# Cross-attention with a mixture of experts: scores masked out of PSUM by VectorE in one max-min instruction, bias added in ScalarE's square

## The diff under test

The relu pass on ScalarE is taken out. Where the queries are copied from PSUM, ScalarE now multiplies them by the scale. VectorE reads the scores from PSUM in `scalar_tensor_tensor`: the maximum with `lowest` (minus the bias), then the minimum with `bound`, into `probs`. ScalarE's square adds the bias. `bound` is now the huge number minus the bias where the key is open and minus the bias where it is shut; it is built by two dependent instructions of 128x512 in place of two independent ones of 128x256. `lowest` is built once, ahead of the loop. TensorE's wait before it overwrites `sc` is now for the mask and not for the relu.

```diff
...
@@ -365,7 +366,7 @@
         def scores(i, c):
             at_least(pe, q_ready, 2 * i + c // 2 + 1)
             at_least(pe, k_ready, 2 * i + c // 2 + 1)
-            at_least(pe, positive, 8 * i + 2 * c)
+            at_least(pe, masked, 8 * i + 2 * c)
             for st in range(ST):
                 for h in range(4):
                     rows = slice(HEAD_DIM * h, HEAD_DIM * (h + 1))
...
@@ -524,24 +525,14 @@
         def queries_out(n, u):
             at_least(act, q_done, 2 * n + u + 1)
             at_least(act, scores_ready, 4 * (n - 1) + 2 * (u + 1))
-            copy(q_t[:, 2 * u:2 * u + 2, :],
-                 psum[:, (2, 0)[u], :].rearrange("p (c s) -> p c s", c=2)).then_inc(q_ready, 1)
-
-        def relu(i, c):
-
-            at_least(act, av_ready, 4 * i + c - 1)
-            at_least(act, scores_ready, 4 * i + c + 1)
-            for pair in range(2):
-                heads = slice(2 * pair, 2 * pair + 2)
-                nc.scalar.activation(probs[:, c % 2, heads, :, :].rearrange("p h t s -> p (h t s)"),
-                                     sc[:, heads, :].rearrange("p h s -> p (h s)"), ACT.Relu,
-                                     bias=nbias[:, 0:1], scale=scale).then_inc(positive, 1)
+            nc.scalar.activation(q_t[:, 2 * u:2 * u + 2, :], psum[:, (2, 0)[u], :].rearrange("p (c s) -> p c s", c=2), ACT.Copy,
+                                 scale=scale).then_inc(q_ready, 1)
 
         def square(i, c):
             for pair in range(2):
                 at_least(act, masked, 8 * i + 2 * c + pair + 1)
                 x = probs[:, c % 2, 2 * pair:2 * pair + 2, :, :].rearrange("p h t s -> p (h t s)")
-                nc.scalar.activation(x, x, ACT.Square).then_inc(probs_ready, 1)
+                nc.scalar.activation(x, x, ACT.Square, bias=nbias[:, 0:1]).then_inc(probs_ready, 1)
 
         def v_out(n, t):
             at_least(act, v_done, ST * n + t + 1)
...
@@ -576,14 +567,12 @@
 
         def body(i, back=True, more=True):
             j, n = i - 1, i + 1
-            relu(i, 0)
             if more:
                 context_high(n)
             square(i, 0)
             expert_high(nth_half(i))
             if more:
                 tokens_high(n, 0)
-            relu(i, 1)
             if more:
                 tokens_high(n, 1)
             square(i, 1)
...
@@ -593,7 +582,6 @@
             if not more:
                 act.wait_ge(q_done, 2 * B)
                 shared.tokens_high(act, 0, 0)
-            relu(i, 2)
             if back:
                 xn2t_out(j, 0)
                 xn2t_out(j, 1)
...
@@ -604,7 +592,6 @@
                 shared.tokens_high(act, 1, 1)
             if back:
                 gate_parts_out(j)
-            relu(i, 3)
             expert_high(nth_half(i) + 1)
             square(i, 3)
             if more:
...
@@ -708,8 +695,9 @@
             at_least(dve, mask_loaded, 16 * (i + 1))
             at_least(dve, masked, 8 * i)
             big = float(np.finfo(np.float32).max)
-            for t in range(ST):
-                nc.vector.tensor_scalar(bound[:, t, :], mask[:, t, :], -big, big, ALU.mult, ALU.add).then_inc(bound_ready, 1)
+            nc.vector.tensor_scalar(bound[:], mask[:], 0.0, big, ALU.is_equal, ALU.mult).then_inc(bound_begun, 1)
+            at_least(dve, bound_begun, i + 1)
+            nc.vector.tensor_scalar(bound[:], bound[:], nbias[:, 0:1], None, ALU.subtract).then_inc(bound_ready, ST)
 
         def keys_out(n, u):
             at_least(dve, k_done, 2 * n + u + 1)
...
@@ -718,12 +706,16 @@
                                   psum[:, 1, :].rearrange("p (c s) -> p c s", c=2)).then_inc(k_ready, 1)
 
         def apply_mask(i, c):
+
             at_least(dve, bound_ready, ST * (i + 1))
+            at_least(dve, av_ready, 4 * i + c - 1)
+            at_least(dve, scores_ready, 4 * i + c + 1)
             allowed = bound[:].rearrange("p (o t) s -> p o (t s)", o=1).to_broadcast([P, 2, ST * S])
             for pair in range(2):
-                at_least(dve, positive, 8 * i + 2 * c + pair + 1)
-                x = probs[:, c % 2, 2 * pair:2 * pair + 2, :, :].rearrange("p h t s -> p h (t s)")
-                nc.vector.tensor_tensor(x, x, allowed, ALU.min).then_inc(masked, 1)
+                heads = slice(2 * pair, 2 * pair + 2)
+                nc.vector.scalar_tensor_tensor(out=probs[:, c % 2, heads, :, :].rearrange("p h t s -> p h (t s)"),
+                                               in0=sc[:, heads, :], scalar=lowest[:, 0:1], in1=allowed,
+                                               op0=ALU.max, op1=ALU.min).then_inc(masked, 1)
 
         def divide(i, c):
 
...
@@ -792,6 +784,10 @@
         weight_low(3)
         moments1(1)
         normalise1(1)
+        dve.wait_ge(consts_loaded, 16 * 2)
+        nc.vector.tensor_scalar(lowest[:], nbias[:], -1.0, None, ALU.mult).then_inc(lowest_ready, 1)
+        dve.wait_ge(lowest_ready, 1)
+        dve.wait_ge(w_low, 4)
         make_bound(0)
         body(0, back=False)
         body(1)
...
```

More of the change, by code:

```diff
@@ L85, in stage_attend @@
                         "spacer", "eps"))
+    lowest = sb["lowest"]
     xn, xn_t, q_t, k_t, v_nat, probs, den, rec, o_all, o_t, x1, xn2, xn2_t, part, part_high, part_low = (
@@ L110, in stage_attend @@
                          "gate_ready", "o_high", "part_high_ready"))
-    positive, probs_ready = sem("positive"), sem("probs_ready")
+    probs_ready = sem("probs_ready")
     w_low, xn_low, stats1, var1, xn_ready, stats2, var2, xn2_ready, x1_ready, bound_ready = (
@@ L115, in stage_attend @@
                          "x1_ready", "bound_ready"))
-    k_ready, masked, den_ready, rec_ready, o_ready = (
-        sem(n) for n in ("k_ready", "masked", "den_ready", "rec_ready", "o_ready"))
+    k_ready, masked, den_ready, rec_ready, o_ready, bound_begun, lowest_ready = (
+        sem(n) for n in ("k_ready", "masked", "den_ready", "rec_ready", "o_ready", "bound_begun", "lowest_ready"))
     eps1, rstd1, eps2, rstd2, ctx_low, o_low, part_low_ready = (
@@ L473, in body @@
             else:
-                pe.wait_ge(positive, 8 * B)
+                pe.wait_ge(masked, 8 * B)
                 shared.up(pe, 0, 0, 0)
@@ L1626, in memory_map @@
            ("gate_parts", [P, S], F32), ("wg", [P, C, HEAD_DIM], F32), ("pick_expert", [P, E], F32), ("ident", [P, P], F32),
-           ("ones", [P, HEAD_DIM], F32), ("minus_half", [P, ST], F32), ("nbias_all", [P, 1], F32), ("stats", [P, 2, ST, 6], F32),
+           ("ones", [P, HEAD_DIM], F32), ("minus_half", [P, ST], F32), ("nbias_all", [P, 1], F32), ("lowest", [P, 1], F32), ("stats", [P, 2, ST, 6], F32),
            ("mean_var", [P, 2, ST, 2], F32), ("var_eps", [P, 2, ST], F32), ("rstd", [P, 2, ST], F32), ("spacer", [P, 2], F32),
```

## The computation

```python
def sparse_norm(scores, nbias):
    t = jax.nn.relu(scores + nbias[0])
    t = t * t
    return t / (t.sum(-1, keepdims=True) + IEPS)

rq = (iQ @ Wq.T).reshape(b, q, H, ADIM)
kv = (iK @ Wkv.T).reshape(b, s, 2, H, ADIM)
rk, rv = (kv[:, :, 0], kv[:, :, 1])
scores = jnp.einsum('bqhd,bshd->bhqs', rq, rk) / sqrt(ADIM)
scores = jnp.where(mask[:, None, :, :], jnp.float32(-1e+32), scores)
attn = sparse_norm(scores, nbias)
o = jnp.einsum('bhqs,bshd->bqhd', attn, rv).reshape(b, q, H * ADIM)
...
x = x + attention(layernorm(x), ctx, mask)
x = x + experts(layernorm(x))
```

## Baseline

| | |
|---|---|
| Median of 3 runs (lowest to highest) | 1770.79 us (1768.41 to 1771.12) |
| The profiled execution's own time | 1776.8 us |
| Its span in the trace | 1775.1 us |
| PE busy over the span | 1638.6 us (92%) |
| DVE busy | 1051.4 us (59%) |
| ACT busy | 683.0 us (38%) |
| POOL busy | 795.0 us (45%) |
| relu, L536 ACT, 128 of 128x1024 | 135.7 us, 1113 ns each |
| mask, L726 DVE, 128 of 128x1024 | 193.9 us, 1556 ns each |
| square, L544 ACT, 128 of 128x1024 | 132.9 us, 1065 ns each |

### Profiler output for the unedited kernel

How to read it: one execution, slowest core, us unless ns; L and a number is a source line. 1 busy time by engine, 2 the same in 40 slices (tenths; PEclk the granted TensorE clock), 3 DMA queues, 4 the chain that set the end, 5 groups by cost and what they waited for, 6 DMA issues and landing times.

```text
span 1775.1 us, 38216 instructions
## 1 busy us (share of the span) xinstructions
PE 1638.6 (92%) x11332; PEld 1333.7 (75%) x11333; DVE 1051.4 (59%) x1634; ACT 683.0 (38%) x1053; POOL 795.0 (45%) x756
## 2 busy tenths in 40 slices
PE   5888999999999885888999898999999999999996
PEld 5666777777777673877999776778888887778785
DVE  4777777777776875479666533444444444444443
ACT  4556666666666565211211112222222222222221
POOL 1443443444434442105662114555556555555553
PEclk9999999999999997989999999999999999999999
DMA  4565565555565657232222527777888777877774
GB/s 186 179 218 202 195 211 205 207 190 190 189 208 181 232 212 281 86 93 97 82 75 69 197 69 168 179 179 181 206 210 177 184 183 180 183 182 178 179 178 60
DMA packets 104418, 304.46 MB, mean 172 GB/s; under 512 B 14480, under 2 KB 16528, under 8 KB 103824
## 3 DMA queue, kind: packets, MB, share of 16 engines
q1 hardware_dynamic: 72080, 226.81, 36.4%
q0 software_dynamic: 32256, 76.70, 23.1%
HBM read 573.74 MB, written 129.24 MB: 396 GB/s over the span
## 4 chain that ended last, share of the span: by engine, by line
PE 60%; DVE 12%; issue 11%; POOL 7%; ACT 4%; DMA 3%; SPq 1%; POOLq 0%; ACTq 0%; DVEq 0%
PE banks L63 51%; PE banks L1398 3%; POOL expert_part_low L276 3%; DVE probs L726 3%; DVE rec L733 2%; PE banks L387 2%; PE banks L1422 2%; POOL rstd L266 2%; ACT probs L536 1%; DMA expert_part<-in_w_experts 1%; ACT expert_part_high L575 1%; POOL o_t L281 1%; DMA expert_weights<-weights_low 1%; PE banks L372 1%; ACT probs L544 1%
## 5 line engine op out<-in xcount | busy, mean ns | idle before, releaser
L63 PE MATMUL banks<-expert_weights,rows_t 128*128 x1728 | 470.1, 409 | 12.5 <-DMA expert_weights<-weights_low 6.0
L63 PEld LDWEIGHTS banks<-expert_weights,rows_t 128*128 128x128 f32 x1728 | 305.2, 190 | 70.4 <-issue 19.6
L1342 POOL DMA_INDIRECT out_rows<-result,row_of_place x144 | 229.3, 1593 | 215.8 <-DVE result L1525 134.2
L726 DVE TENSOR_TENSOR probs<-probs,bound 128x1024 f32<-128x1024 f32 x128 | 193.9, 1556 | 105.9 <-ACT probs L536 105.6
L63 PE MATMUL banks<-expert_weights,hidden_t 128*128 x864 | 223.3, 394 | 1.2 <-DVE hidden_t L1517 1.2
L1327 POOL DMA_INDIRECT rows<-xn_rows,token_of_place x144 | 151.7, 1053 | 136.5 <-DMA out_rows<-shared_base 49.2
L63 PE MATMUL banks<-shared_tokens_split,shared_w 128*128 128x256 f32 x1536 | 195.1, 289 | 9.3 <-DVE shared_tokens_split L944 9.3
L63 PEld LDWEIGHTS banks<-shared_tokens_split,shared_w 128*128 128x128 f32 x1536 | 192.5, 197 | 13.2 <-DVE shared_tokens_split L944 10.6
L63 PEld LDWEIGHTS banks<-expert_weights,hidden_t 128*128 128x128 f32 x864 | 158.8, 188 | 42.0 <-issue 2.2
L276 POOL TENSOR_TENSOR expert_part_low<-expert_part,expert_part_high 128x1536 fp32r<-128x1536 f32 x36 | 142.3, 3952 | 92.7 <-ACT expert_part_high L575 92.7
L1525 DVE TENSOR_SCALAR result<-banks,rows 128x512 f32<-128x512 f32 x144 | 108.1, 751 | 111.6 <-PE banks L63 111.6
(11 more groups left out here) (179 smaller groups left out, 2398.0 us busy)
## 6 DMA issues: line engine op xcount, KB each, us to landing
expert_weights<-weights_high SPq DMA_DIRECT2D x144, 1536.0 KB
expert_weights<-weights_low SPq DMA_DIRECT2D x144, 1536.0 KB
expert_part<-in_w_experts SPq DMA_DIRECT2D x36, 768.0 KB, 6.0
weights_high<-expert_part_high SPq DMA_DIRECT2D x36, 768.0 KB, 3.3
weights_low<-expert_part_low SPq DMA_DIRECT2D x36, 768.0 KB, 4.0
ctx_in<-in_ctx_t SPq DMA_DIRECT2D x16, 512.0 KB, 4.1
x_in<-in_x SPq DMA_DIRECT2D x16, 512.0 KB, 6.0
x_res<-in_x SPq DMA_DIRECT2D x16, 512.0 KB, 7.7
```

What stands on the lines that cost most here:

```text
L63: instruction = nc.tensor.matmul(out, left, right, start=(first and n == 0 and k == 0), stop=(last and n == len(pairs) - 1 and k == 2))
L726: nc.vector.tensor_tensor(x, x, allowed, ALU.min).then_inc(masked, 1)
L1342: pool.indirect_dma_start(T["out"], bass.IndirectOffsetOnAxis(ap=plan["row"][:, b:b + 1], axis=0), result[:, b % 4, :], None, bounds_check ...
```

## On the chip

Slower: a run takes 2.7% more time than it did.

| | before | after |
|---|---|---|
| Median (lowest to highest) | 1770.95 us (1768.41 to 1778.5) | 1820.28 us (1818.17 to 1826.04) |
| Ratio to before | | 1.0268, 95% interval 1.0239 to 1.0297 |
| Profiled execution, its span | 1776.8 us, 1775.1 us | 1826.04 us, 1824.3 us |
| DVE busy | 1051.4 us | 1063.8 us |
| ACT busy | 683.0 us | 568.9 us |

What follows compares the result with a forecast made beforehand. TensorE nearly full, waiting on VectorE's steps from second mask to last divide. Ten even items win about 10 us, the first two and last four about 8: together 18 us, giving 1753 us, range 1738 to 1765.

Steps and rivals of the forecast that it cites:

- The weight split: ScalarE's copy and GpSimd's subtraction of expert weights, after relu and square: expected to start earlier; no size given.
- the row: VectorE's close sequence of steps from the second mask to the divide before the last attend; 1.4 us less on VectorE.
- What bounds the kernel: TensorE nearly full, busy 38.3 of 40.3 us a batch item; at most about 2 us an item to win.
- The second mask: VectorE's mask pair beside GpSimd's subtraction: from 3.76 us to 2.36 us out of PSUM; estimated gain 1.0 us an item.
- The wait that the prediction named: TensorE's longest wait, 1.09 us an item, for VectorE's divide before the last attend.
- The way to the other side: Fused mask from PSUM at half speed, 2.2 us each, adding about 8 us VectorE an item: about 1815 us; slower 0.07.

## Review

### Why the prediction was wrong

The prediction was 1753 us, faster by 18 us; the kernel took 1820.28 us, 2.7% slower.

**The main cause.** With the relu gone from ScalarE, the copy that makes the high part of an item's second piece of expert weights runs earlier: it ends 1.9 us after GpSimd's `rstd` in the kernel before and 0.1 us ahead of it after. GpSimd's subtraction for the low part then starts at the same moment as VectorE's first layer norm step, which waits for that same `rstd`. The two instructions of the layer norm step take 4.27 us in place of 1.00, and VectorE's mask of the fourth chunk of heads, its divide and TensorE's last attend come 3.3 us later. When GpSimd was made to wait for the layer norm step, and nothing else was altered, the kernel took 1753.41 us, 0.9868 of the kernel before measured beside it. When the same collision was made in the kernel before, by moving that one copy ahead of the relu, it took 1847.33 us, 1.0414 of before. With the subtraction cut into three instructions it took 1799.01 us, 1.0124 of before. So the collision is shown to be both needed for the loss and enough for one.

**Its size.** The collision costs 5.2 us an item, over nine items in a row. In one item, taken apart, it costs 4.90 us (44.16 against 39.26 us): 3.26 us is TensorE's longer wait (4.46 against 1.20 us) and 1.64 us the lower clock behind it, since the attend and the projection of the values take 2.95 and 6.29 us, against 1.87 and 5.73 us without the collision. In the item behind that one the lower clock costs 0.4 us more (TensorE busy for 40.13 against 39.70 us).

**The weight split: the step that failed.** ScalarE copies a piece of expert weights and GpSimd subtracts, twice in an item. The prediction said that the split which starts after relu and square "should come earlier too, so that they don't hold the row up instead". For the first piece of an item this came true: its subtraction began 3.2 us ahead of the second mask, where it had been 1.95 us. The prediction took earlier for harmless and did not ask what the second piece would meet at its new place. The trace of the kernel before held the answer: the second piece's subtraction started only 1.05 us after the layer norm step had ended, because the relu stood ahead of its copy. And the prediction itself had seen what GpSimd's subtraction does to a VectorE instruction that works from SBUF to SBUF: it used that only to take time off.

**What bounds the kernel: right, but for one joint.** The prediction said that TensorE is nearly full and waits for VectorE's row of steps from the second mask up to the divide before the last attend. All the runs moved the time through that wait: 1.20 us with the collision avoided, 3.15 us with the subtraction in three, 4.37 us with the collision made in the kernel before, and 4.46 us in the kernel after. But the row is not VectorE's alone, as the prediction had it. In the kernel before already, VectorE stands idle for 2.29 us ahead of the layer norm step, while its divide's result goes through ScalarE's copy and GpSimd's low part, and GpSimd takes `rstd` only behind that. It is at this joint that the collision happened.

**The second mask: right in time and gain.** The prediction read the 3.76 us of the second mask beside GpSimd's subtraction as the two engines in each other's way, and gave the fused mask from PSUM 2.36 us for a pair. It takes 2.47 us, also while GpSimd subtracts. With the collision avoided, the row from the start of the second mask to the last attend took 22.09 us in place of 23.16, and the item 39.27 us in place of 40.36: 1.09 us less, where 1.0 us was estimated. The wait that the prediction named did not shrink, though (1.20 us against 1.09 before). TensorE came to it earlier, since two shorter waits were gone: 0.4 us for VectorE's low part of the tokens behind the second mask, and 0.5 us for ScalarE's copy of the tokens behind the third relu. That the kernel with the subtraction held back took just the 1753 us that had been forecast is in part luck: against the kernel before measured beside it, 1777.02 us, the gain is 23.6 us and not 18.

**The way to the other side: wrong in its cause.** It gave about 1815 us for a fused mask at half speed, 2.2 us each. The mask took 1.28 us; that the figure lies near the result is chance. Its 8 us of added VectorE time an item are also counted against the forecast for the fused mask; against the old masks, 193.9 us over 16 items, they would be 5.5 us.

**Which instructions meet.** The layer norm instruction, from SBUF to SBUF, took 0.55 us alone and 3.81 us beside a subtraction of 3.49 us. The fused mask, with one input in PSUM, took 2.46 us a pair alone and 2.47 us beside one. The Trainium skill, "SBUF — State Buffer", section "Who interferes with whom", says that VectorE and GpSimd share a port pair as an exclusive lock for a whole instruction, that a `tensor_scalar` can take it in its two-port modes and an instruction with two SBUF inputs contends too, and that a VectorE instruction with at most one SBUF input, outside those modes, does not. By that rule, the traces agree on which instructions meet; that the layer norm instruction ran in a two-port mode is inferred from the collision alone. The run with the subtraction in thirds agrees on the length of the lock, an instruction at a time: 1.5 us for each layer norm instruction, beside a first piece of 1.27 us.

### What to carry to other kernels

When a pass is taken off an engine with time to spare, list what stands behind it on that engine, and follow each step to the engine that it releases: what will start earlier, and beside what. A step that one instruction releases on two engines at once is a collision waiting for the moment when the other inputs are ready early enough. If the work that moved up is off the path, hold it back with one more wait, as here, where this was worth 3.9% (by the ratios to the kernel before measured beside each, 0.9868 and 1.0268).

### What the runs showed of the hardware

- The order of the recorded starts does not say which engine is held up. In the kernel after, the layer norm instruction is recorded from 342.59 us and GpSimd's subtraction from 342.63 us, and it was the layer norm that lost 3.3 us, while the subtraction kept its 3.49 us. The duration against an undisturbed one tells it.
- Where the starts lie further apart, the later instruction paid. In the kernel before, the second mask began 1.95 us behind a subtraction and took 3.76 us a pair in place of 2.36, the subtraction 3.50 us; the fourth mask began 1.14 us ahead of one and kept its 2.35 us, while the subtraction took 4.56 us. GpSimd had time to spare there: it stood idle for 4.51 us behind its next instruction.
- The granted clock stayed at 1.00 behind TensorE's wait of 1.20 us and fell behind those of 3.15, 4.37 and 4.46 us: the stretch after them had a mean of 0.73 (subtraction in thirds), 0.57 (collision in the kernel before) and 0.62 (kernel after) of full speed, a mix of the two levels of 1.2 and 2.4 GHz. So a late step on VectorE was paid for about one and a half times (4.90 us for a wait longer by 3.26 us).
- Cutting GpSimd's instruction in three took the cost from 5.23 us an item down to 3.56 us (42.83 against 39.27), not to a third. Two VectorE instructions in a row each waited out a piece, so TensorE's wait was still 1.95 us longer (3.15 against 1.20), and the lower clock behind it cost nearly as much as beside the whole instruction (1.57 against 1.64 us, in the attend and the projection of the values).
